# Centring two pairs of images at once with 64x64 products in the quarters of the TensorE array

## What was changed

The two pairs whose inputs are held at the same time are centred together, chunk by chunk: for each chunk four 64x64 products, one for each image of the two pairs, are placed in the quarters of the array. One bank then holds the first images of both pairs, the next bank their second images, so the chunk that the later steps see is made of one image of each pair, and the store to the scratch tensor puts the rows back in order. Seven chunks of two pairs make 14 such tiles, as before. All inputs of the first two pairs are loaded at the start, and a chunk of both inputs is loaded again once it is centred. Centring uses banks 0 to 3 (two chunks in flight); the sums of squares use bank 4 (before, 2 and 3), the factor for the multiplication bank 5 (before, 4 and 5), the turned sums bank 6 and the turned parts bank 7 (before, both in 6 and 7, by group).

```diff
--- before.py
+++ after.py
@@ -180,6 +180,7 @@
     x_d = x.rearrange("(p i) c h w -> p (i c) (h w)", i=2)
     out_d = out.rearrange("(p i) c h w -> p (i c) (h w)", i=2)
     v_d = nc.dram_tensor("v_scratch", [NP, 128, PIX], F32, kind="Internal").ap()
+    v_four = v_d.rearrange("(q h) (i c) n -> q i h c n", h=2, i=2)
 
     with ExitStack() as ctx:
         def sb(name, shape, dt=F32):
@@ -365,9 +366,14 @@
             n = 7 * tau.n + j
             return n, not peeled(n) or -first <= n < TOTAL - last
 
-        def x_tile(p):
-
-            return xin if p.r == 0 else x2_b
+        def x_tile(h):
+
+            return xin if h == 0 else x2_b
+
+        def p1_tile(p, k):
+
+            j = NCH * p.r + k
+            return j // 2, j % 2
 
         def squares(k):
 
@@ -383,27 +389,30 @@
                 cols = slice(0, first) if done in (x_a, v_a) else slice(first, PIX)
                 sp.dma_start(dst[:, cols], src[p.n, :, cols]).then_inc(done, 16)
 
-            def p1_load(p, k):
+            def p1_load(four, k, h):
                 passed(sp)
-                sp.dma_start(x_tile(p)[:, at(k)], x_d[p.n, :, at(k)]).then_inc(p_x[p.r][k], 16)
+                sp.dma_start(x_tile(h)[:, at(k)], x_d[2 * four + h, :, at(k)]).then_inc(p_x[h][k], 16)
 
             def p1_store(p, k):
                 wait(sp, p_v, 7 * p.n + k + 1)
                 passed(sp)
                 wait(sp, v_stored[k], 16 * p.n)
                 passed(sp)
-                sp.dma_start(v_d[p.n, :, at(k)], x1t[:, p.r, at(k)]).then_inc(v_stored[k], 16)
+                chunk, i = p1_tile(p, k)
+                sp.dma_start(v_four[p.h, i, :, :, at(chunk)], x1t[:, p.r, at(k)]).then_inc(v_stored[k], 16)
 
             def p1_step(tau):
-                nxt = tau + 1
+                nxt = tau + 2
                 for j in range(NCH):
                     if nxt.live():
-                        wait(sp, p_center, 7 * (tau.n - 1) + j + 1)
-                        p1_load(nxt, j)
+                        chunk, h = p1_tile(tau, j)
+                        sp.wait_ge(p_center, 14 * tau.h + 2 * chunk + 2)
+                        p1_load(nxt.h, chunk, h)
                     on(tau, j, P1_NORM, p1_store)
 
             for k in range(NCH):
-                p1_load(Pair(0, 0), k)
+                for h in range(2):
+                    p1_load(0, k, h)
 
             sp.wait_ge(zeroed, 1)
             for d in range(2):
@@ -516,35 +525,46 @@
 
 
             def p1_center(p, k):
-                g = 7 * p.n + k
-                pe.wait_ge(p_x[p.r][k], 16 * p.h + 16)
-                b = (p.r + k) % 2
-                wait(pe, p_sq, g - 1)
-                pe.matmul(bank[b][:, :CH], center[:, :], x_tile(p)[:, at(k)], start=True, stop=True).then_inc(p_center, 1)
+
+                chunk, i = p1_tile(p, k)
+                if i:
+                    return
+                g, b = 7 * p.n + k, 2 * (chunk % 2)
+                for h in range(2):
+                    pe.wait_ge(p_x[h][chunk], 16 * p.h + 16)
+                wait(pe, p_sq, g - (2 if chunk else 0))
+                passed(pe)
+                for n, (i, h) in enumerate(((0, 0), (1, 1), (0, 1), (1, 0))):
+                    rows, cols = slice(i * C, (i + 1) * C), slice(h * C, (h + 1) * C)
+                    mm = pe.matmul(bank[b + i][cols, :CH], center[rows, rows], x_tile(h)[rows, at(chunk)],
+                                   start=True, stop=True)
+                    if n >= 2:
+                        mm.then_inc(p_center, 1)
 
             def p1_var(p, a):
 
                 n = 2 * p.n + a
                 pe.wait_ge(p_sq, 7 * p.n + P1_GROUP[a][-1] + 1)
-                wait(pe, p_stat_done, n - 1)
+                wait(pe, p_stat_done, n)
                 for q, k in enumerate(P1_GROUP[a]):
-                    mm = pixel_sums(bank[2 + a], q, squares(k))
+                    mm = pixel_sums(bank[4], q, squares(k))
                 mm.then_inc(p_var, 1)
 
             def p1_var_turn(p, a):
                 n = 2 * p.n + a
                 pe.wait_ge(p_stat_done, n + 1)
-                wait(pe, p_ct, n - 1)
-                if p.first() and a == 1:
-                    pe.wait_ge(taps_ready, 6)
-                to_pixels(bank[6 + a], p_stat[0:QUAD * len(P1_GROUP[a]), a, :]).then_inc(p_var_t, 1)
+                wait(pe, p_read, n)
+                to_pixels(bank[6], p_stat[0:QUAD * len(P1_GROUP[a]), a, :]).then_inc(p_var_t, 1)
 
             def p1_parts_turn(p, a):
 
                 n = 2 * p.n + a
                 pe.wait_ge(p_split, 4 * n + 4)
+                wait(pe, p_ct, n)
+                if p.first() and a == 0:
+                    pe.wait_ge(taps_ready, 6)
                 for t in range(NT):
-                    mm = pe.transpose(bank[6 + a][:, :].bitcast(BF16)[0:P1_ROWS, t * TP:(t + 1) * TP], pcs[:, a, t, :],
+                    mm = pe.transpose(bank[7][:, :].bitcast(BF16)[0:P1_ROWS, t * TP:(t + 1) * TP], pcs[:, a, t, :],
                                       identb[0:TP, 0:TP])
                 mm.then_inc(p_parts, 1)
 
@@ -552,8 +572,8 @@
                 g = 7 * p.n + k
                 a = int(k in P1_GROUP[1])
                 pe.wait_ge(p_ct, 2 * p.n + a + 1)
-                wait(pe, p_v, g - 1)
-                pe.matmul(bank[4 + (p.r + k) % 2][:, :CH], p1_pick[:, k - P1_GROUP[a][0], :], pct[:, a, :],
+                wait(pe, p_v, g)
+                pe.matmul(bank[5][:, :CH], p1_pick[:, k - P1_GROUP[a][0], :], pct[:, a, :],
                           start=True, stop=True).then_inc(p_turn, 1)
 
             def p1_step(tau):
@@ -802,7 +822,8 @@
 
             def p1_squares(p, k):
                 g = 7 * p.n + k
-                b = (p.r + k) % 2
+                chunk, i = p1_tile(p, k)
+                b = 2 * (chunk % 2) + i
                 act.wait_ge(p_center, g + 1)
                 wait(act, v_stored[k], 16 * (p.n - 1))
                 wait(act, p_bn, g - 2 * NCH + 1)
@@ -815,13 +836,13 @@
                 rows = QUAD * len(P1_GROUP[a])
                 act.wait_ge(p_var, n + 1)
                 wait(act, p_var_t, n - 1)
-                nc.scalar.activation(p_stat[0:rows, a, :], bank[2 + a][0:rows, :CH], ACT.Copy).then_inc(p_stat_done, 1)
+                nc.scalar.activation(p_stat[0:rows, a, :], bank[4][0:rows, :CH], ACT.Copy).then_inc(p_stat_done, 1)
 
             def p1_parts(p, a):
                 n = 2 * p.n + a
                 act.wait_ge(p_parts, n + 1)
                 wait(act, p_turn, 7 * (p.n - 1) + P1_GROUP[a][-1] + 1)
-                nc.scalar.activation(pct[:, a, :], bank[6 + a][:, :].bitcast(BF16)[0:P1_ROWS, 0:CH],
+                nc.scalar.activation(pct[:, a, :], bank[7][:, :].bitcast(BF16)[0:P1_ROWS, 0:CH],
                                      ACT.Copy).then_inc(p_ct, 1)
 
             def p1_step(tau):
@@ -1003,7 +1024,7 @@
                 wait(dve, p_rstd, n)
                 nc.vector.tensor_scalar(
                     pvar[:, cols].rearrange("p (k t i) -> p t k i", t=NT, i=2),
-                    bank[6 + a][0:TP, 0:NT * QUAD * chunks].rearrange("p (t k r) -> p t k r", t=NT, r=QUAD)[:, :, :, 0:2],
+                    bank[6][0:TP, 0:NT * QUAD * chunks].rearrange("p (t k r) -> p t k r", t=NT, r=QUAD)[:, :, :, 0:2],
                     EPS_LN1, None, ALU.add).then_inc(p_read, 1)
                 dve.wait_ge(p_read, n + 1)
                 nc.vector.tensor_scalar(rti[:, cols], pvar[:, cols].bitcast(I32), 1, None,
@@ -1040,7 +1061,7 @@
                 g = 7 * p.n + k
                 dve.wait_ge(p_turn, g + 1)
                 dve.wait_ge(p_copied, g + 1)
-                nc.vector.tensor_tensor(x1t[:, p.r, at(k)], bank[4 + (p.r + k) % 2][:, :CH], x1t[:, p.r, at(k)],
+                nc.vector.tensor_tensor(x1t[:, p.r, at(k)], bank[5][:, :CH], x1t[:, p.r, at(k)],
                                         ALU.mult).then_inc(p_v, 1)
 
             def p1_bn(p, k):
```

## The computation

```python
def _ln_c(v, eps=1e-06):
    m = jnp.mean(v, axis=1, keepdims=True)
    s = jnp.var(v, axis=1, keepdims=True)
    return (v - m) / jnp.sqrt(s + eps)
...
x = x + _L0_conv_ref(_ln_c(x), gamma, beta_bn, W, b)   # starts with mean and var over (0, 2, 3)
t = _to_tokens(x)
t = t + _L0_ffn_ref(_ln_t(t), router_w, w1, b1, w2, b2)
```

## Where the time went without the edit

| | before |
|---|---|
| median time | 1754.85 us |
| the profiled execution, its time | 1753.31 us |
| the profiled execution, its span | 1751.5 us |
| TensorE (PE) busy | 1664.3 us (95%) |
| VectorE (DVE) busy | 1352.7 us (77%) |
| ScalarE (ACT) busy | 1229.2 us (70%) |
| GpSimd (POOL) busy | 692.3 us (40%) |
| granted TensorE clock, mean | 0.975 |

### Profiler output for the unedited kernel

How to read it: one execution, slowest core, us unless ns; L and a number is a source line. 1 busy time by engine, 2 the same in 40 slices (tenths; PEclk the granted TensorE clock), 3 DMA queues, 4 the chain that set the end, 5 groups by cost and what they waited for, 6 DMA issues and landing times.

```text
span 1751.5 us, 43959 instructions
## 1 busy us (share of the span) xinstructions
PE 1664.3 (95%) x10257; PEld 639.5 (37%) x10257; DVE 1352.7 (77%) x4982; ACT 1229.2 (70%) x2223; POOL 692.3 (40%) x2180
## 2 busy tenths in 40 slices
PE   6999958799999999999999999999999999999998
PEld 2333313233333333333333333333333333333332
DVE  3888842788888887887878887888788888888886
ACT  5666648777777777777767777777677777656554
POOL 2444402644444443444434434444344444444310
PEclk8999957899999999999999999999999999999999
DMA  5888634221212122121212121212121211110000
GB/s 168 260 257 253 221 130 133 82 76 51 79 50 72 59 64 65 47 75 57 71 58 73 60 73 59 70 62 70 59 73 60 73 60 51 36 43 17 22 22 27
DMA packets 80803, 146.23 MB, mean 83 GB/s; under 512 B 14224, under 2 KB 72064, under 8 KB 80544
## 3 DMA queue, kind: packets, MB, share of 16 engines
q1 hardware_dynamic: 79520, 142.52, 25.6%
q10 hardware_dynamic: 1024, 0.85, 0.2%
HBM read 78.64 MB, written 51.38 MB: 74 GB/s over the span
## 4 chain that ended last, share of the span: by engine, by line
PE 77%; issue 9%; POOL 5%; DVE 5%; ACT 2%; SPq 1%; POOLq 1%; DVEq 0%; DMA 0%; ACTq 0%
PE bank L716 23%; PE bank L741 20%; PE bank L646 7%; PE bank L488 6%; PE bank L683 5%; PE bank L727 4%; PE bank L503 4%; PE bank L495 4%; PE bank L738 2%; POOL rtz L1343 1%; POOL rtz L1344 1%; PE bank L702 1%; POOL rtz L1342 1%; POOL prt L1345 1%; ACT hid L905 1%
## 5 line engine op out<-in xcount | busy, mean ns | idle before, releaser
L1180 DVE TENSOR_TENSOR hs<-bank,hid 128x448 f32<-128x448 f32 x896 | 553.8, 619 | 226.5 <-ACT hid L905 225.5
L905 ACT ACTIVATE hid<-bank,b1s 128x448 f32<-128x448 f32 x896 | 520.2, 632 | 220.6 <-PE bank L716 218.1
L716 PE MATMUL bank<-u,w1s 64*128 64x448 f32 x1792 | 459.5, 588 | 8.8 <-issue 5.1
L741 PE MATMUL bank<-hs,w2s 128*64 128x448 f32 x1792 | 426.6, 552 | 0.8 <-DVE hs L1180 0.8
L1342 POOL TENSOR_TENSOR rtz<-rt 112x8 f32<-112x8 f32 x336 | 67.8, 202 | 427.8 <-DVE rt L1161 409.8
L716 PEld LDWEIGHTS bank<-u,w1s 64*128 64x128 f32 x1792 | 135.5, 184 | 223.0 <-ACT hid L905 160.6
L1398 POOL TENSOR_TENSOR x1t<-x1t,u 128x448 f32<-128x448 f32 x112 | 138.0, 1232 | 175.6 <-DVE u L1170 175.6
L846 ACT ACTIVATE xs<-vt,par 64x448 bf16<-64x448 f32 x224 | 170.2, 760 | 15.8 <-DVE par L1085 14.3
L741 PEld LDWEIGHTS bank<-hs,w2s 128*64 128x64 f32 x1792 | 112.3, 136 | 154.4 <-issue 126.4
L727 PE MATMUL bank<-ct,spread 64*128 64x448 bf16 x896 | 160.0, 350 | 5.6 <-DVE hs L1180 4.6
L861 ACT ACTIVATE yr<-bank,par 128x448 f32<-128x448 f32 x112 | 81.2, 725 | 113.6 <-PE bank L646 113.6
(11 more groups left out here) (130 smaller groups left out, 2543.5 us busy)
## 6 DMA issues: line engine op xcount, KB each, us to landing
v_scratch<-x1t SPq DMA_DIRECT2D x112, 224.0 KB, 2.9
out_dram<-ob SPq DMA_DIRECT2D x112, 224.0 KB, 2.0
vt<-v_scratch SPq DMA_DIRECT2D x16, 896.0 KB, 4.8
xin<-in_x_dram SPq DMA_DIRECT2D x16, 896.0 KB, 4.8
xs<-xs SPq DMA_DIRECT2D x224, 58.0 KB, 2.0
xin<-in_x_dram SPq DMA_DIRECT2D x56, 224.0 KB, 3.6
xs<-in_x_dram SPq DMA_DIRECT2D x56, 224.0 KB, 3.5
vt<-v_scratch SPq DMA_DIRECT2D x16, 672.0 KB, 4.1
```

Source lines behind the costliest of these rows:

```text
L716: pe.matmul(z_b[i][:, :CH], w1s[rows, m * 128:(m + 1) * 128], u[rows, k, :], start=True, stop=True).then_inc(z_ps, 1)
L741: mm = pe.matmul(rows[i], w2s[:, m, :], hs[:, 2 * (m % 2) + i, :], start=False, stop=(m == EP - 1))
L905: nc.scalar.activation(hid[:, 2 * (m % 2) + i, :], z_b[i][:, :CH], ACT.Gelu, bias=b1s[:, m:m + 1]).then_inc(h_done, 1)
L1180: nc.vector.tensor_tensor(hs[:, h, :], cb_b[i][:, :CH], hid[:, h, :], ALU.mult).then_inc(s_done, 1)
```

## Measured

The edit cost 20.7% of the run time.

The changed kernel takes 2117.5 us against 1754.4 us for the kernel before in the same comparison: a ratio of 1.2071 (95% interval 1.2048 to 1.2094). It is 363 us slower. One of its six executions took 2393.8 us, at a mean granted clock of 0.69 where the other five had 0.85 to 0.86, and is left out of the ratio.

The account below looks back on a forecast made before the run. The prediction took TensorE to bound the first stage, with VectorE and DMA close behind; 16 us saved over some 14 pairs, less 4 us for the later start, made 12 us less: 1743 us, range 1728 to 1758.

Parts of the forecast that it names:

- The store was counted as unchanged: First stage, stores to the scratch tensor: must land before their buffers are copied into again; DMA about 10.4 us a pair.
- TensorE bounded the first stage: First stage, up to about 231 us: TensorE bounds it, busy 12.1 of 12.6 us a pair.
- Four quarter products in the time of one full product: Centring in the first stage: quarter products overlap, four in one full product's time, so centring's 7.1 us a pair halves.
- TensorE's work falls to 8.5 us a pair: First stage: with centring halved, TensorE's busy time falls to some 8.5 us a pair.
- The pair to 11.4 us: First stage: a pair takes 11.4 us, 1.2 us less over some 14 pairs, 16 us.
- Single banks and shared turns: First stage: multiply (0.62 us) and its feeding matmul (0.36 us) share one bank and alternate, so TensorE runs less far ahead.
- VectorE's floor of 10.4: First stage: VectorE needs about 10.4 us a pair, the floor that keeps some of TensorE's saving from coming back.
- slower way: First stage: quarters run only two at once, TensorE keeps 12.1 us a pair; about 1766 us; chance of slower 0.16.
- The start 4 us later: Start of the kernel: 14 input loads rather than 7 go ahead of the weight loads, SyncE waits for centring; 4 us charged.

Follow-up runs that it names:

- the changed kernel with the plain store: The changed kernel with its store alone put back to one transfer of 128 rows to one block, as in the kernel before: 1798.8 us, ratio 1.0263.

## Review

### Why the prediction was wrong

**The store was counted as unchanged; this is the step that failed.** The prediction named the stores only as something that "must land before their buffers are copied into again" and took DMA at its old 10.4 us a pair. The change writes each 128-row store to the scratch tensor to two blocks of 64 rows in two pairs, in one transfer whose outermost dimension is 2. That is the main cause of the measured outcome: the kernel before with this store alone takes 2118.4 us, the changed kernel 2117.5 us. Such a store is carried by two of the 16 DMA engines (share 0.13, 51 GB/s), takes 4.5 us for its 229,376 bytes, and a chunk takes 5 us, 35 us a pair rather than 12.5. (An estimate of the rest: each of the two engines has 64 rows of a store and, if a load is spread over all 16, 8 rows of it, so 4.5 x 72 / 64 = 5.1 us.) With the 128 rows in 16 blocks in place of 2 the kernel before took 1755.1 us, no more than without the edit. The Trainium skill, DMA: Bandwidth & Descriptors, section "Why a DMA increments its semaphore by 16 and not by 1", says that a transfer uses the largest number of engines, up to 16, that divides the size of the slowest dimension on both of its sides. By that rule a destination of 2 x 64 rows gets two engines, and the trace agrees: 0.13 of 16.

**TensorE bounded the first stage: right.** In the kernel before it was busy 24.02 of 25 us at full clock.

**Four quarter products in the time of one full product: right.** At full clock the eight matmuls of the four quarters, a chunk of two pairs, end 0.99 us after the first began; one full 128x128 product, a chunk of one pair, took 1.02 us.

**TensorE's work falls to 8.5 us a pair: right at full clock. The pair to 11.4 us: wrong, at either clock, and the clock was taken as fixed.** With the store put back alone the changed kernel took 1798.8 us, 45 us more than the kernel before, and 16.0 us a pair. In its two 10.24 us stretches at full clock TensorE was busy for 8.8 us a pair, but the pair took 12.0 us, hardly less than the 12.5 us before: the work saved came back as waits. And TensorE, waiting more, did not keep its clock: granted at 1.00 from 70 to 200 us in the kernel before, it fell to a mean of 0.64 there, a centring matmul took 976 ns rather than 559, and in the 20.48 us at half clock between those two stretches a pair took 17.9 us. That the clock costs time was tested by adding work: with three of seven chunks centred twice the clock was 0.90 and the time 1770.9 us, with all of them 0.96 and 1785.2 us. The Trainium skill, TensorE: Matmul & The Clock Gate, section "HAM oscillation — how this bites in real kernels", describes a kernel in which TensorE waits between short bursts of products and is put back to half rate each time. In the changed kernel with the store put back the clock agrees, 0.50 and 1.00 by turns; the waits differ, as that kernel waits for DMA and TensorE here mostly for VectorE's multiplications, 1.5 us at the longest from 60 to 200 us.

**Single banks and shared turns cost something: right in kind, undersized.** With the store put back, TensorE idled 13.1 of 130 us ahead of the matmul that feeds a multiplication, until the multiplication before it had read the one bank; with two banks it was 0.0 us. With all chunks centred twice, at clock 0.96, a pair took 14.4 us though TensorE had only its old amount of centring to do. The forecast put 1.0 us a pair on top of VectorE's floor of 10.4 for this and all other waits, and its slower way half a microsecond for the banks. What part of the rest the bank has, and what part the longer run of centring, was not isolated.

**The start 4 us later: right.** The last transfer that the preparation of the weights waits for landed at 24.5 us before, and at 28.4 us in the changed kernel with the plain store (29.3 us in the changed kernel as it is).

**The slower way was the wrong one.** It rested on quarters that run only two at once (1766 us); the quarters run four at once, and neither the store nor the clock was in it.

### What to carry to other kernels

When a change regroups data, read every transfer whose access pattern it touches, and look first at the size of the outermost dimension on both sides: bytes and row lengths can be the same while the number of DMA engines falls from 16 to 2. And when TensorE is the engine that bounds a stage at full clock, work taken from it need not shorten the stage: here about a quarter of TensorE's time was saved, and the pair took 12.0 us rather than 12.5 at full clock and 17.9 us at half clock. Ask what clock the stage will be granted once TensorE waits, and which new waits (here one bank where there were two) stand between the stage and the next engine's floor.

### What was not expected of the hardware

- A few engines hold up the whole queue: while stores sat on two engines at 51 GB/s, loads, whose bursts reach 380 GB/s, took 12.1 us to land rather than 3.6, and SyncE spent 3.2 to 4.6 us issuing one load, where it spends 0.34 us otherwise.
- The issue of a store on SyncE depends on its form: 0.35 us for 128 rows in one block, 0.56 us in 2 or in 16 blocks. With 16 blocks this cost the kernel nothing that could be measured.
- Useless matmuls made the kernel faster: with the store put back, 1798.8 us without them, 1770.9 us with three of seven chunks centred twice.
